# GpSimd's order in a cross attention: integers of the weights and the movement of the next tile

## The chip, the cores and the metric

One Trainium2 chip, 8 cores, each running the same program on its own data. The time is the device time of the slowest core in microseconds (us). Nothing is exchanged between the cores. Of a core, five engines matter: TensorE (PE; PEld is its weight load), VectorE (DVE), ScalarE (ACT), GpSimd (POOL) and SyncE (SP), which only issues DMAs here.

## The reference

A decoder of two layers over x of 2 x 2048 x 512 and a context of 2 x 77 x 512. The part that matters:

```python
x = x + _L0_attn_ref(_layernorm(x), Wq, Wk, Wv)          # q_hat * (sum over tokens of k_hat * v) / 2048
x = x + _L0_xattn_ref(_layernorm(x), ctx, ctx, mask, ...) # 16 heads of 32, 77 keys, causal
x = x + _L0_ffn_ref(_layernorm(x), w1, b1, w2, b2)        # weights rounded to -1, 0, 1; activations to 8 bits
...                                                       # layer 1: another attention, cross attention, experts

def weight_quant(w):
    scale = 1.0 / jnp.clip(jnp.mean(jnp.abs(w)), 1e-05)
    q = jnp.clip(jnp.round(w * scale), -1.0, 1.0) / scale
```

The attention of layer 0 gives each token its normalised query times one vector of 512 numbers for the whole sequence (`gf`). So its result is a product of two tensors, which is added to x when the cross attention reads the tile.

## The kernel before

Cores 0 to 3 hold the first sequence, cores 4 to 7 the second. In layer 0 each core works through all 16 tiles (TB) of 128 tokens. A phase is a block with a program for each engine; between two phases all engines meet. The change lies in `l0_cross_attention`, whose instructions carry the prefix `x_`.

Every engine's program there is a list of pairs (lag, stage) given to `run_stages`: in loop step i it calls each stage in the order of the list for tile i - lag. So the order of the list is the order of an engine's queue. An engine works strictly in that order; `reached` waits until another engine has counted up to tile t, and `freed` waits until a buffer that alternates between two tiles is free.

What one tile passes through:

- GpSimd `move` (L488): `moved = q_hat * gf`, 128x512.
- VectorE `statistics`: adds `moved` to x (L518), statistics (L521) and mean and variance (L525), with a tiny copy (L63) ahead of two of these. GpSimd `layernorm_scale` (L494, L496): the root, `rstd`. VectorE `normalise` (L531): `xn`.
- TensorE turns `xn` (L710), ScalarE takes the high half (`xh`, L674), VectorE the low half (`low_xn`, L538), TensorE makes the queries (L731), ScalarE keeps them (L654).
- TensorE: scores in two halves (L751, L755; the second half waits for the exponentials of the first). VectorE `tops` (L547): the negated maxima of 4 heads an instruction, two instructions a half. ScalarE: 16 exponentials (L665).
- VectorE `divide(0)` and `divide(1)`: reciprocals of 8 sums (L556) and the division of 8 heads (L558), 128x616; each division counts up `probs_ready`.
- TensorE turns the probabilities (L768: `turn_first` waits for the first division, the rest for the second), ScalarE copies them (L685), TensorE mixes the values (L781), ScalarE and VectorE split the result (L692; `low_a`, L567), TensorE projects it (L721), VectorE `residual` adds it to x (L573).

Beside that, the weights of the feed-forward network are prepared in 8 chunks of 128x2048, one a step from step 2 to 9: VectorE `round_weights` clips, scales and rounds in two passes (L593, L595) and counts up `scaled`; GpSimd `integers_of_weights` (L502) turns the chunk into bf16 integers. Their reader is the next phase. From step 10 on, VectorE also works ahead on the next layer norm and quantisation of 8 tiles (`early`, L600 to L638), and GpSimd on its roots (L409).

VectorE's list, in words: `low_xn` (lag 1), `tops` of the first half (2), `round_weights` (2), the early work (10 to 12), `residual` (4), `statistics` (0), `tops` of the second half (2), `normalise` (0), the two divisions (2), `low_a` (3). ScalarE's: queries kept, `xh`, copies and exponentials in turns, `low_a`'s high half last. GpSimd's list is the one that is changed:

```python
run_stages(pool, [(0, move), (0, layernorm_scale), (2, chunk(integers_of_weights)), (AHEAD + 1, early(roots))])
```

So `move` of tile i + 1 is issued right behind the integers of step i, and the integers of step i right behind the root of tile i, which waits for VectorE's mean and variance of that tile.

Of the kernel before, what the change touches and what calls it, by code (L numbers as in the profile page):

```python
# [8 lines left out]
ALU = mybir.AluOpType  # L9
# [10 lines left out]
TB = S // P  # L20
# [16 lines left out]
def run_stages(eng, stages, n=TB):  # L37

    for i in range(n + max(lag for lag, _ in stages)):
        for lag, stage in stages:  # L40
            if 0 <= i - lag < n:
                stage(i - lag, (i - lag) % 2)


def reached(eng, sem, t, k=1, per=1):

    eng.wait_ge(sem, t * per + k)


def freed(eng, sem, t, k=1, per=1, back=2, n=TB):  # L50

    t = min(t - back, n - 1)
    if t >= 0:
        eng.wait_ge(sem, t * per + k)
# [345 lines left out]
def two_norms(nc, pool, r, v, eps, minus_half, done, t):  # L400


    r = [r[:, n:n + 1] for n in range(ROOTS)]
    steps = [(r[0], v, eps[:], ALU.add), (r[1], r[0], minus_half[:, 0:1], ALU.pow), (r[2], v, r[1], ALU.mult),
             (r[3], r[2], r[1], ALU.mult), (r[4], r[3], eps[:], ALU.add), (r[5], r[4], minus_half[:, 0:1], ALU.pow)]
    for n, (out, a, b, op) in enumerate(steps):
        if n:
            reached(pool, done, t, n, ROOTS)
        nc.gpsimd.tensor_tensor(out, a, b, op).then_inc(done, 1)  # L409


def l0_cross_attention(nc, d, x, q_hat, gf, x0, ffn, ident, identb, ones, minus_half, eps, consts):


    with ExitStack() as ctx:
        ph = Phase(nc, ctx, "x0")
        WQ, WO = range(2)
        moved = ph.sb("moved", [P, 2, D])
# [45 lines left out]
        def early(stage):  # L464

            return lambda t, p: stage(t, p) if t < EARLY else None
# [10 lines left out]
        AHEAD = 10  # L477

        def chunk(stage):

            return lambda t, p: stage(t) if t < FFN_CHUNKS else None

        @block.gpsimd
        def _(pool):
            def move(t, p):

                freed(pool, x_moved, t)
                nc.gpsimd.tensor_tensor(moved[:, p], q_hat[:, t], gf[:], ALU.mult).then_inc(moved_ready, 1)  # L488

            def layernorm_scale(t, p):  # L490

                reached(pool, mv_ready, t)
                freed(pool, xn_ready, t)
                nc.gpsimd.tensor_tensor(var_eps[:, p:p + 1], mv[:, p, 1:2], eps[:], ALU.add).then_inc(var_ready, 1)  # L494
                reached(pool, var_ready, t)
                nc.gpsimd.tensor_tensor(rstd[:, p:p + 1], var_eps[:, p:p + 1], minus_half[:, 0:1],  # L496
                                        ALU.pow).then_inc(rstd_ready, 1)

            def integers_of_weights(u):

                pool.wait_ge(scaled, u + 1)
                nc.gpsimd.tensor_scalar(ffn.ternary(u), ffn.raw(u), -ROUND, 1.0, ALU.add, ALU.mult).then_inc(w_ready, 1)  # L502

            def roots(t, p):

                reached(pool, new_mv_ready, t)
                freed(pool, rounded, t)
                two_norms(nc, pool, new_rs[:, p], new_mv[:, p, 1:2], eps, minus_half, root_ready, t)

            nc.gpsimd.memset(ones16[:], 1.0).then_inc(ones_made, 1)  # L510
            run_stages(pool, [(0, move), (0, layernorm_scale), (2, chunk(integers_of_weights)), (AHEAD + 1, early(roots))])

        @block.vector
        def _(dve):
# [2249 lines left out]
```

## Time and profile before

| | us |
|---|---|
| median of 3 runs (1096.59 to 1098.36) | 1098.07 |
| profiled execution, whole | 1097.0 |
| its span on the slowest core (core 3) | 1095.2 |
| spans of the 8 cores | 1086.3 to 1095.2 |
| granted TensorE clock, by core | 0.954 to 0.962 |
| busy: PE, DVE, ACT, POOL | 967.0, 762.1, 648.2, 364.4 |

The profile is one execution, seen on its slowest core. Times are us from the start of the span. A row of a timeline gives the start, the duration, the engine, the line, the operation, output <- inputs, the shape and the count; in brackets stands the idle time before it and what ended it. An instruction starts up to 0.1 us before the one ahead of it has ended, as VectorE and TensorE are pipelined. The first cross attention lies between about 167 and 385 us.

### The profile page before, as it was taken

Reading aid. Unit: us, or ns where it says so; the run is one execution under the profiler, and the core shown is the slowest. Engines: PE = TensorE matmul, PEld = TensorE weight load, DVE = VectorE, ACT = ScalarE, POOL = GpSimd, SP = SyncE. Lnnn points to the kernel's source line nnn. Section 1 sums busy time; section 2 is a strip of 40 time slices with the busy share of each in tenths; the row PEclk is TensorE's granted clock in tenths of the full one; section 3 lists DMA queues with packets and bytes.
Section 4 is the critical chain, followed back from the end, with each engine's and each line's share of the span. In section 5 each row is a group of like instructions: output and inputs, shape, how many; then the busy total and the mean of one; then the engine's idle time right before and its main releaser. Section 6 shows DMA issues by size and latency. Waiting matters only on the chain. (4 is left out here: it accounts for less than half of the span.)

```text
span 1095.2 us, 25271 instructions; the slowest of 8 cores (1086.3 to 1095.2 us)
## 1 busy us (share of the span) xinstructions
PE 967.0 (88%) x9835; PEld 651.4 (59%) x9835; DVE 762.1 (70%) x1565; ACT 648.2 (59%) x1422; POOL 364.4 (33%) x636
## 2 busy tenths in 40 slices
PE   4999985899999848988869999999999995998996
PEld 1454444666666414444447778777777663577885
DVE  4435426999898636799837888888888874556553
ACT  3334372676777538888947657666666532327663
POOL 2333433222343126788730122322222233232000
PEclk9999997999999879999989999999999995899999
DMA  8400800000000060000020000100000001514550
GB/s 274 155 2 20 288 1 1 2 2 1 2 2 3 1 202 1 1 1 1 1 84 2 2 2 3 40 2 3 2 2 2 2 2 34 185 40 154 193 157 37
DMA packets 13455, 52.25 MB, mean 48 GB/s; under 512 B 2635, under 2 KB 2891, under 8 KB 10008
## 3 DMA queue, kind: packets, MB, share of 16 engines
q1 hardware_dynamic: 12904, 47.49, 13.1%
q10 hardware_dynamic: 432, 3.15, 0.9%
q8 instruction: 79, 1.29, 0.5%
q14 instruction: 40, 0.33, 0.1%
HBM read 49.58 MB, written 1.05 MB: 46 GB/s over the span
## 5 line engine op out<-in xcount | busy, mean ns | idle before, releaser
L665 ACT ACTIVATE x_probs<-x_banks,x_ntop 128x77 f32<-128x77 f32 x256 | 79.1, 336 | 28.0 <-DVE x_ntop L547 28.0
L1127 PE MATMUL f_banks<-store_first,f_qxT 128*128 128x512 bf16 x128 | 41.9, 411 | 24.2 <-ACT f_qxT L1063 24.2
L1137 PE MATMUL f_banks<-store_store,f_qhT 128*128 128x512 bf16 x256 | 57.9, 379 | 2.3 <-DVE all_x L1048 1.5
L2277 DVE TENSOR_TENSOR store_store<-store_store 128x1024 bf16<-128x1024 f32 x30 | 37.2, 1241 | 28.1 <-ACT store_store L2355 28.0
L1012 DVE SCALAR_TENSOR_TENSOR f_hid<-f_banks,store_scale,f_b 128x512 f32<-128x512 f32 x64 | 45.3, 745 | 15.9 <-DMA f_b<-in_b_f 11.2
L665 ACT ACTIVATION_READ_ACCUMULATOR x_probs<-x_banks,x_ntop 128x1 f32 x256 | 55.3, 216 | 0.0
L1872 PE MATMUL a_banks<-a_xh,store_wh 128*128 128x128 bf16 x512 | 50.5, 222 | 3.2 <-ACT a_v L1706 1.8
L2607 PE MATMUL l_banks<-all_x,store_store 128*128 128x256 bf16 x384 | 48.2, 276 | 4.2 <-DVE all_x L2333 3.2
L1872 PE MATMUL a_banks<-a_xl,store_wh 128*128 128x128 bf16 x512 | 50.3, 222 | 0.0
L1872 PE MATMUL a_banks<-a_xh,store_wl 128*128 128x128 bf16 x512 | 50.2, 221 | 0.0
L356 PE MATMUL a_banks<-a_wh,a_xl 128*128 128x512 bf16 x192 | 50.2, 384 | 0.0
L356 PE MATMUL a_banks<-a_wh,a_xh 128*128 128x512 bf16 x192 | 50.2, 384 | 0.0
L356 PE MATMUL a_banks<-a_wl,a_xh 128*128 128x512 bf16 x192 | 49.7, 382 | 0.0
L1019 DVE TENSOR_REDUCE f_ah<-f_hid 128x1 f32<-128x2048 f32 x16 | 36.6, 2285 | 15.9 <-ACT f_hid L1075 15.4
L768 PE MATMUL x_banks<-all_ident,x_probs 128*77 128x128 f32 x256 | 38.3, 283 | 10.0 <-DVE x_probs L558 10.0
L685 ACT COPY x_pT<-x_banks 77x512 f32<-77x512 f32 x64 | 35.2, 591 | 19.7 <-PE x_banks L768 19.7
L1075 ACT ACTIVATE f_hid<-f_hid 128x2048 f32<-128x2048 f32 x16 | 30.6, 1910 | 25.1 <-DVE f_hid L1012 25.1
L1137 PEld LDWEIGHTS f_banks<-store_store,f_qhT 128*128 128x128 bf16 x256 | 24.9, 98 | 32.3 <-DVE all_x L1048 1.6
L2607 PEld LDWEIGHTS l_banks<-all_x,store_store 128*128 128x128 bf16 x384 | 37.6, 99 | 10.0 <-DVE all_x L2333 4.0
L494 POOL TENSOR_TENSOR x_var_eps<-x_mv,all_eps 128x1 f32<-128x1 f32 x16 | 3.0, 189 | 117.4 <-DVE x_mv L525 117.4
L236 DVE TENSOR_SCALAR l_q_hat<-a_banks,a_rnorm 128x512 f32<-128x512 f32 x16 | 12.0, 751 | 42.9 <-POOL a_rnorm L207 42.9
L1559 DVE TENSOR_TENSOR store_memory<-a_banks,store_memory 32x132 f32<-32x132 f32 x128 | 36.8, 288 | 6.7 <-PE a_banks L1852 3.6
(419 smaller groups left out, 2906.2 us busy)
## 6 DMA issues: line engine op xcount, KB each, us to landing
store_store<-in_w_f SPq DMA_DIRECT2D x32, 512.0 KB, 3.5
store_store<-in_w_f SPq DMA_DIRECT2D x8, 1024.0 KB, 16.4
all_x<-in_x SPq DMA_DIRECT2D x16, 256.0 KB, 3.2
store_store<-in_w_x SPq DMA_DIRECT2D x4, 1024.0 KB, 10.2
store_store<-in_w_a ACTq DMA_DIRECT2D x3, 1024.0 KB, 11.0
store_store<-in_w_x0q SPq DMA_DIRECT2D x1, 1024.0 KB, 8.3
store_store<-in_w_x0k SPq DMA_DIRECT2D x1, 1024.0 KB, 11.3
store_store<-in_w_x0v SPq DMA_DIRECT2D x1, 1024.0 KB, 13.5
```

The costliest lines, as they stand in the source:

```text
L356: mm = nc.tensor.matmul(bank, s[:, p, c, :], half[:, j, c, :], start=n + c == 0, stop=n == 2 and c == DC - 1)
L665: e = nc.scalar.activation(probs[:, p, h], psS(j)[:, n], ACT.Exp, bias=ntop[:, p, h:h + 1], accum_out=total[:, p, h:h + 1])
L685: nc.scalar.copy(pT[:, g % 2].rearrange("k n t -> k (n t)"), psP(g)).then_inc(pT_ready, 1)
L768: mm = nc.tensor.transpose(psP(g)[:, n * P:(n + 1) * P], probs[:, p, g * HC + n, :], ident[:])
L1012: nc.vector.scalar_tensor_tensor(out=hid[:, p, cols], in0=psH(n), scalar=ffn.scale[:, t:t + 1], in1=b1[:, cols], op0=ALU.mult, op1=ALU.add ...
L1019: nc.vector.tensor_reduce(ah[:, p, 0:1], hid[:, p], AX_X, ALU.max, apply_absolute_value=True).then_inc(toph_ready, 1)
L1127: mm = nc.tensor.matmul(psH(n), qxT[:, p, c, :], ffn.up(c)[:, n * D:(n + 1) * D], start=c == 0, stop=c == DC - 1)
L1137: mm = nc.tensor.matmul(psY, qhT[:, p, c, :], ffn.down(c), start=c == 0, stop=c == FC - 1)
L1559: nc.vector.tensor_tensor(block, psM[r, :, g], block, ALU.add).then_inc(m_ready, 1)
L1872: mm = nc.tensor.matmul(bank[:, j * P:(j + 1) * P], w[:, weight, c, j * P:(j + 1) * P], s[:, p, c, :], start=n + c == 0, stop=n == 2 and c ...
L2277: nc.vector.tensor_tensor(wl[:, r].rearrange("p w c t -> p (w c t)"), raw[:, r], wh[:, r].rearrange("p w c t -> p (w c t)"), ALU.subtract) ...
L2607: mm = nc.tensor.matmul(psE(j), w[:, r, 1, j], s[:, g % 2], start=f == 0 and n == 0, stop=f == FC - 1 and n == 2, skip_group_check=True)
```

## The change

GpSimd's list is put in another order. `move` of tile 0 is issued ahead of the loop, and those of tiles 1 and 2 in steps 0 and 1, behind a wait for `normalise` of tile 0 and 1 (`first_moves`). From step 2 on, `next_move` waits for the second division of tile i - 2 and then moves tile i + 1. The integers of weights stand first in a step: they wait for the rounding of their chunk alone, no longer behind the root of tile i. The instructions, their number and their data stay as they were.

```diff
-            def move(t, p):
+            def move(t):
 
                 freed(pool, x_moved, t)
-                nc.gpsimd.tensor_tensor(moved[:, p], q_hat[:, t], gf[:], ALU.mult).then_inc(moved_ready, 1)
+                nc.gpsimd.tensor_tensor(moved[:, t % 2], q_hat[:, t], gf[:], ALU.mult).then_inc(moved_ready, 1)
+
+            def first_moves(t, p):
+
+                if t < 2:
+                    reached(pool, xn_ready, t)
+                    move(t + 1)
+
+            def next_move(t, p):
+
+                if t + 3 < TB:
+                    reached(pool, probs_ready, t, 2, 2)
+                    move(t + 3)
...
-            run_stages(pool, [(0, move), (0, layernorm_scale), (2, chunk(integers_of_weights)), (AHEAD + 1, early(roots))])
+            move(0)
+            run_stages(pool, [(2, chunk(integers_of_weights)), (0, layernorm_scale), (AHEAD + 1, early(roots)),
+                              (0, first_moves), (2, next_move)])
```

## Rows read from the trace of the kernel before

**Rows 1.** Stretches of time: busy us and count of each engine, granted clock, DMA share.

```profile
core 3: us, PE busy (x) PEld busy (x) DVE busy (x) ACT busy (x) POOL busy (x), PEclk, DMA share, GB/s
165.00:182.00 17.00, 8.48 (x70) 6.48 (x68) 8.60 (x19) 1.71 (x3) 5.38 (x8) 0.68 0.00 1
...
206.25:281.72 75.47, 68.72 (x793) 47.50 (x792) 73.78 (x114) 52.84 (x234) 24.08 (x24) 1.00 0.01 2
281.72:356.00 74.28, 73.79 (x842) 50.02 (x841) 64.13 (x161) 57.57 (x257) 26.35 (x57) 1.00 0.01 2
```

**Rows 2.** Timeline of VectorE, step 5.

```profile
218.83 0.86 DVE L547 TENSOR_REDUCE x_ntop<-x_banks 128x4 f32<-128x308 f32 x2
...
220.92 1.23 DVE L595 TENSOR_SCALAR store_store<-store_store 128x2048 f32<-128x2048 f32 x1
222.06 0.68 DVE L573 TENSOR_TENSOR all_x<-x_banks,all_x 128x512 f32<-128x512 f32 x1
222.66 0.68 DVE L518 TENSOR_TENSOR all_x<-all_x,x_moved 128x512 f32<-128x512 f32 x1
...
224.39 0.86 DVE L547 TENSOR_REDUCE x_ntop<-x_banks 128x4 f32<-128x308 f32 x2
225.34 2.12 DVE L531 TENSOR_SCALAR x_xn<-all_x,x_mv,x_rstd 128x512 f32<-128x512 f32 x1
...
227.60 1.64 DVE L558 TENSOR_TENSOR x_probs<-x_probs,x_inv 128x616 f32<-128x616 f32 x1
```

**Rows 3.** Timeline of GpSimd, the same step.

```profile
225.28 1.90 POOL L502 TENSOR_SCALAR store_store<-store_store 128x2048 bf16<-128x2048 f32 x1
227.14 1.44 POOL L488 TENSOR_TENSOR x_moved<-l_q_hat,l_gf 128x512 f32<-128x512 f32 x1
```

**Rows 4.** Timeline of VectorE, step 13, without a weight chunk.

```profile
316.19 0.85 DVE L547 TENSOR_REDUCE x_ntop<-x_banks 128x4 f32<-128x308 f32 x2
...
322.43 0.83 DVE L547 TENSOR_REDUCE x_ntop<-x_banks 128x4 f32<-128x308 f32 x2
323.45 0.55 DVE L531 TENSOR_SCALAR x_xn<-all_x,x_mv,x_rstd 128x512 f32<-128x512 f32 x1 [0.18 <-POOL x_rstd L496]
...
324.14 0.80 DVE L558 TENSOR_TENSOR x_probs<-x_probs,x_inv 128x616 f32<-128x616 f32 x1
325.51 0.20 DVE L556 RECIPROCAL x_inv<-x_total 128x8 f32<-128x8 f32 x1 [0.57 <-ACT x_probs L665]
...
327.66 0.85 DVE L547 TENSOR_REDUCE x_ntop<-x_banks 128x4 f32<-128x308 f32 x2
```

**Rows 5.** Timeline of VectorE in two later phases, beside GpSimd instructions.

```profile
466.40 0.15 DVE L63 COPY all_carried<-all_minus_half 128x1 f32<-128x1 f32 x1
...
645.26 0.95 DVE L1587 TENSOR_TENSOR a_a<-a_a,a_from_memory 128x512 f32<-128x512 f32 x1
```

**Rows 6.** Timeline of GpSimd: step 13, and the two places of rows 5.

```profile
326.12 1.55 POOL L488 TENSOR_TENSOR x_moved<-l_q_hat,l_gf 128x512 f32<-128x512 f32 x1
...
465.47 1.90 POOL L923 TENSOR_SCALAR f_qh<-f_hid 128x2048 bf16<-128x2048 f32 x1
...
644.51 1.15 POOL L1339 TENSOR_TENSOR store_first<-store_store,store_first 128x512 bf16<-128x512 f32 x1
```

**Rows 7.** Timeline of VectorE, steps 0, 2 to 4 and 11.

```profile
171.71 1.48 DVE L531 TENSOR_SCALAR x_xn<-all_x,x_mv,x_rstd 128x512 f32<-128x512 f32 x1 [0.94 <-POOL x_rstd L496]
...
190.46 1.64 DVE L558 TENSOR_TENSOR x_probs<-x_probs,x_inv 128x616 f32<-128x616 f32 x1
...
194.27 0.86 DVE L547 TENSOR_REDUCE x_ntop<-x_banks 128x4 f32<-128x308 f32 x2 [0.62 <-PE x_banks L755]
...
199.17 0.83 DVE L547 TENSOR_REDUCE x_ntop<-x_banks 128x4 f32<-128x308 f32 x2
...
206.25 0.86 DVE L547 TENSOR_REDUCE x_ntop<-x_banks 128x4 f32<-128x308 f32 x2
...
301.83 1.76 DVE L558 TENSOR_TENSOR x_probs<-x_probs,x_inv 128x616 f32<-128x616 f32 x1
```

**Rows 8.** Timeline of TensorE, step 2: the turning of tile 2.

```profile
190.69 0.60 PE L710 MATMUL x_banks<-all_ident,x_xn 128*128 128x128 f32 x4
```

## The prediction, made before the change was run

> **What bounds the kernel now.** I read four views in this order: the stretches of time (which engine is full where the change lies), VectorE's timeline over one tile, GpSimd's beside it, and then places elsewhere in the trace where the two engines overlap. The first cross attention runs from about 167 us to 385 us. Its steady tiles with a weight chunk (loop steps 4 to 9) fill 75.47 us, 12.58 us a step, and VectorE is busy for 73.78 us of that; TensorE is idle for 75.47 - 68.72 = 6.75 us, 1.12 us a step. In the steps after them TensorE is busy 73.79 of 74.28 us, so there it sets the pace [rows 1]. VectorE's timeline shows what it spends: the first division takes 1.64 us and `normalise` 2.12 us [rows 2], while from step 12 on, with nothing large beside them, the same forms take 0.80 and 0.55 us [rows 4]. Both long cases lie beside a GpSimd instruction: `normalise` (225.34) beside the integers of weights (225.28 to 227.18), the division (227.60) beside `move` (227.14 to 228.58) [rows 2, 3]. Each ends a fixed time after GpSimd: 227.46 is 0.28 behind 227.18, 229.24 is 0.66 behind 228.58. So these two forms stand still until GpSimd's instruction is over, then run.
>
> Not every form does. The carry copy L63, 0.15 us long, ran and ended while 0.8 us of a 1.90 us GpSimd instruction of exactly the integers' form was left [rows 5, 6]. A sum of two SBUF tensors of 128x512, the form of `statistics` L518, took 0.95 us beside GpSimd's L1339 and ended at 646.21, 0.55 behind its end at 645.66 [rows 5, 6]. It also holds the other way: `move` at 326.12 took 1.55 us, ending 1.12 us behind the second division that was running when it came [rows 4, 6]. And moves behind the second division do not slow the work there: the next `tops` starts at 327.66, 2.15 us behind the reciprocal at 325.51, with that move running from 326.12 to 327.67 beside `low_a` and `low_xn` [rows 4, 6].
>
> The loop that sets a step of 12.58 us (first `tops` at 206.25 and at 218.83, [rows 2, 7]) is: first `tops` (218.83) to the end of the first division (229.24), 10.41 us, and from there TensorE's turning of that half and the next scores, 2.17 us, to the next `tops`.
>
> **The change, part by part (steps 4 to 9).** Nothing is added or removed; 16 moves and 8 integer passes change places, no DMA is among them.
> - `move` leaves the first division: 1.64 - 0.80 = 0.84 us of VectorE a step. Behind the second division it has until the next L518, over 4 us (the chunk's two passes alone take 2.5), for 1.4 to 1.55 us of work. Its new wait on that division stands last in GpSimd's step: behind it are only the integers of the next chunk, which come later anyway. Cost nothing.
> - The integers leave `normalise`: 2.12 - 0.55 = 1.57 us. They start instead when L595 ends (222.15, with 0.1 us that I allow for the release) and hold GpSimd until 224.15. The residual L573 is already running from 222.06; L518 (222.66) is caught. By the 0.55 us above it ends at 224.70 instead of 223.34, **1.36 us later**; I take 1.3.
> - VectorE's own sum is then 12.58 - 0.84 - 1.57 + 1.3 = 11.5 us. But the second `tops` pass (224.39) is queued behind L518 and moves late by 1.3 us, and what follows it runs on ScalarE: in step 13 the second reciprocal comes 3.08 us behind the second `tops` (322.43 to 325.51), waiting 0.57 us for the exponentials, and the next step's first `tops` 2.15 us behind that [rows 4]. So the new step is (224.39 - 218.83) + 1.3 + 3.08 + 2.15 = **12.1 us**. Over the first division: `normalise` ends about 8.4, the division 9.3 us into the step, plus 2.17 = 11.5, no longer last. TensorE needs 11.47 (316.19 to 327.66). Late next is thus the exponentials' chain, and the gain is 0.5 us a step, 6 x 0.52 = **3.1 us**, not the 1.1 us that TensorE would allow.
>
> **The start (steps 0 to 3).** Here the pipeline fills and every delay is on the path.
> - Step 0: `normalise` takes 1.48 us beside `move` of tile 1 [rows 7]; that move now waits for its end. 1.48 - 0.55 = **0.93 us**. Step 1 frees as much again, but the turning of tile 1 stands behind tile 0's queries on TensorE: nothing.
> - Step 2 has no residual, so L518 is what starts 0.09 us before L595 ends, gets there first and is not caught; GpSimd waits 0.6 us for it, and the root of tile 2, queued behind the integers, is late by 0.8 us, against 1.57 saved. The first division of tile 0 ended at 190.46 + 1.64 = 192.10 [rows 7]; it would come at 190.3 or so without the 0.93, and the turning can start at 190.69 + 0.45 at the earliest, behind TensorE's turning of tile 2 [rows 8]. Gain **1.0 us**.
> - Step 3: `tops` to second `tops` is 4.90 us (194.27 to 199.17) [rows 7], unchanged. With 3.08 + 2.15 behind it this gives 10.1; over the later root and the first division 10.3. Before it was 206.25 - 194.27 = 11.98. Gain **1.7 us**.
>
> **The end (steps 10 to 15).** TensorE bounds; only one place counts: in step 11 the second division is caught by `move` (1.76 us) [rows 7], 0.96 us more than alone; TensorE works on older input meanwhile and should hide half of it. From step 12 on a move spans the same time as now. Gain **0.4 us**.
>
> Sum: 0.93 + 1.0 + 1.7 + 3.1 + 0.4 = **7.1 us**. The profiled execution took 1097.0 us (span 1095.2), which gives 1089.9; the median of the runs lies 1.07 higher, so I predict 1098.07 - 7.1 = **1091.0 us**. Nothing behind this stage is tied to absolute time: the next stage begins with all engines together, so I carry the whole gain through. The clock is the loose part: from 165 to 182 us the granted clock is 0.68 [rows 1], a mix of the lower and the full level; if the rise stays where it is in time, work brought forward is done at the lower level and half of the 0.93 us goes, twice: 1.0 us less.
>
> **A rule against the change.** The row of L63 shows a copy that is not held up by GpSimd. The Trainium skill, "SBUF — State Buffer", section "SBUF: two separate sides", says that VectorE and GpSimd take a shared pair of ports exclusively for a whole instruction, and that an fp32 SBUF-to-SBUF copy is among VectorE's forms that want it. By that the carry copies of steps 2 and 3 would stand behind the integers, and the sum would be rival 3's.
>
> **The rivals.**
> 1. The integers do not catch L518 in steps 4 to 9 (they start over 0.4 us later than I think). For: the trace has no integers that start on a release by VectorE, so 0.1 us is an assumption. Against: `normalise` (225.34) and the integers (225.28) both start at once when they are let go [rows 2, 3]. Then TensorE's 11.47 holds, 6 x 1.1 = 6.6 instead of 3.1: 10.6 us, **1087.5 us**. Chance 0.12.
> 2. L518 is held for longer, 1.8 us or more, and the late second `tops` eats the steady gain: only the other 4.0 us are left, **1094.1 us**. Against: L1587's 0.55. Chance 0.08.
> 3. The carry copies are caught: statistics of tiles 2 and 3 come 1.8 us late, and the 1.0 + 1.7 us of these steps go: 4.4 us, **1093.7 us**. Against: L63's row. Chance 0.04. (By the skill's rule named above.)
> 4. The stage gets shorter but the time does not: the metric is the slowest of 8 cores, and their spans lie 8.9 us apart (the profile table above); another clock grant on one core returns the gain. **1097 us**. Chance 0.07.
> 5. Slower: TensorE, in the fill of the pipeline, is given the lower level for longer because its bursts there are shifted. Place: steps 0 to 3, where 165 to 182 has 0.68 and the later stretches 1.00 [rows 1]. A step of TensorE is 11.47 us of work, and at half the clock it costs up to as much again. It decides from 5 us more at that level than now (then 2 us of gain are left); with one whole step the sum is -7.1 + 11.5 = 4.4 us slower, **1102.5 us**. Against: its idle gaps only shrink. Chance 0.05.
>
> **How the numbers follow.** Forecast 0.64. Faster by over 0.2% (2.2 us, about what a measurement can tell): the forecast and rivals 1 to 3, 0.88; within 0.2%: rival 4, 0.07; slower: rival 5, 0.05. The range reaches from rival 1 less half a microsecond, 1087.0, past rivals 2 and 3 with the clock's 1.0 us to 1096.0; rivals 4 and 5 are left out.
>
> **What the new profile would show.** First division 0.80 and `normalise` 0.55 us in every step; L502 starting within 0.1 us of L595's end in steps 4 to 9; L518 at about 2.0 us there and 0.68 in steps 2 and 3; an idle time of 0.6 to 0.7 us before the second reciprocal, released by ScalarE; steps of 12.1 us; TensorE idle some 0.6 us a step. L518 at 0.68 with steps of 11.5 speaks for rival 1, over 2.5 us for rival 2; L63 over 1 us for rival 3; a lower granted clock before 206 us for rival 5. I am wrong if the exponentials' chain does not set the step.

## The result and the profile after

| | before | after |
|---|---|---|
| median of 6 runs, us | 1097.40 (1095.99 to 1098.85) | 1092.55 (1091.84 to 1094.16) |
| ratio with 95% interval | | 0.9959 [0.9947, 0.9971] |
| profiled execution, its span, us | 1097.0, 1095.2 | 1092.45, 1090.6 |
| spans of the 8 cores, us | 1086.3 to 1095.2 | 1081.7 to 1090.6 |

The change takes off 4.5 us by the ratio (3.2 to 5.8), 4.85 by the medians. The forecast was 7.1: the direction and the range held, the size was too large. In some executions the cores of one die show a lower granted clock and a longer time (one of e7: 0.81 and 1211.39 us, where others have 0.96 and 1082); ratios and medians leave these out. The slowest core is core 3 in both profiles. I go from the steady steps, which came out as worked out, to the start, which did not.

**Steps 4 to 9.** VectorE's timeline of the kernel after, core 3, step 5 and the next `tops`; it answers to [rows 2]:

```profile
219.78 0.85 DVE L561 TENSOR_REDUCE x_ntop<-x_banks 128x4 f32<-128x308 f32 x2
...
221.87 1.23 DVE L609 TENSOR_SCALAR store_store<-store_store 128x2048 f32<-128x2048 f32 x1
223.01 0.69 DVE L587 TENSOR_TENSOR all_x<-x_banks,all_x 128x512 f32<-128x512 f32 x1
223.61 2.01 DVE L532 TENSOR_TENSOR all_x<-all_x,x_moved 128x512 f32<-128x512 f32 x1
...
226.60 0.83 DVE L561 TENSOR_REDUCE x_ntop<-x_banks 128x4 f32<-128x308 f32 x2
227.62 0.55 DVE L545 TENSOR_SCALAR x_xn<-all_x,x_mv,x_rstd 128x512 f32<-128x512 f32 x1 [0.18 <-POOL x_rstd L508]
...
228.31 0.80 DVE L572 TENSOR_TENSOR x_probs<-x_probs,x_inv 128x616 f32<-128x616 f32 x1
229.69 0.20 DVE L570 RECIPROCAL x_inv<-x_total 128x8 f32<-128x8 f32 x1 [0.58 <-ACT x_probs L679]
```

GpSimd's beside it, answering to [rows 3]:

```profile
223.18 1.90 POOL L514 TENSOR_SCALAR store_store<-store_store 128x2048 bf16<-128x2048 f32 x1 [3.17 <-DVE store_store L609]
...
230.81 1.27 POOL L488 TENSOR_TENSOR x_moved<-l_q_hat,l_gf 128x512 f32<-128x512 f32 x1 [3.23 <-DVE x_probs L572]
```

L532 is the L518 of before. `normalise` and the first division have their short times, 0.55 and 0.80 us. The integers start 0.08 us behind the end of the rounding (223.18 against 221.87 + 1.23) and catch L532, which ends at 225.62, 0.54 us behind their end at 225.08. The step is 6.82 us from first to second `tops`, 3.09 from there to the second reciprocal, and 2.15 to the next first `tops`: 12.06. The last two stretches are those of [rows 4].

Stretches of time, core 3 after: three in the start and, last, the six steps (the 75.47 us of [rows 1]). Columns as in [rows 1]; the number behind POOL is the granted clock.

```profile
182.00:188.00 6.00, 2.81 (x20) 1.73 (x19) 5.58 (x10) 2.69 (x17) 1.71 (x1) 0.70 0.00 0
195.00:200.00 5.00, 3.70 (x40) 2.62 (x42) 4.89 (x11) 3.51 (x18) 1.89 (x1) 0.81 0.01 3
200.00:206.00 6.00, 6.00 (x68) 5.62 (x61) 3.50 (x8) 3.63 (x19) 2.34 (x4) 0.59 0.00 0
...
207.72:280.06 72.34, 69.03 (x793) 47.34 (x792) 66.70 (x114) 51.99 (x234) 23.16 (x24) 1.00 0.01 2
```

The first three of the kernel before:

```profile
182.00:188.00 6.00, 2.82 (x27) 2.13 (x25) 5.80 (x12) 3.00 (x19) 0.68 (x2) 0.85 0.00 0
195.00:200.00 5.00, 3.72 (x59) 2.69 (x58) 4.90 (x10) 3.63 (x21) 0.59 (x2) 1.00 0.01 3
200.00:206.00 6.00, 4.32 (x55) 3.57 (x52) 5.74 (x8) 4.73 (x20) 3.43 (x3) 1.00 0.01 3
```

Six steps take 72.34 us instead of 75.47, and TensorE is idle for 3.31 us of them, 0.55 a step.

**Steps 0 to 3.** In all three stretches of the start TensorE's clock on core 3 is lower than before. To take out where a core's span begins, I measure from the last VectorE instruction of the phase before (it makes `gf`) to the first `tops` of a step. The times are differences of starts in VectorE's timelines of each core:

| us | before, 8 cores | after, cores 0, 2, 4 to 7 | after, core 1 | after, core 3 |
|---|---|---|---|---|
| to `tops` of step 2 | 16.17 to 16.62 | 15.63 to 15.94 | 15.33 | 16.10 |
| step 2 | 12.08 | 11.04 | 11.02 | 11.81 |
| step 3 | 11.98 | 11.40 | 13.01 | 13.02 |
| to `tops` of step 4 | 40.23 to 40.69 | 38.08 to 38.39 | 39.36 | 40.93 |
| a step, 4 to 9 | 12.58 | 12.05 | 12.06 | 12.06 |
| steps 10 and 11 | 22.99 | 22.33 | 22.32 | 22.32 |
| to `tops` of step 12 | 138.69 to 139.14 | 132.66 to 133.01 | 134.06 | 135.62 |

The start was to give 3.6 us. Six cores gained 1.9 to 2.5, one 0.9, and core 3, the slowest of this execution, lost 0.6. TensorE's timeline of core 3 after, around the second scores of step 3, shows why:

```profile
197.85 0.31 PE L765 MATMUL x_banks<-l_bias,x_ones 1*128 1x308 bf16 x2 [1.30 <-ACT x_probs L679]
198.09 1.40 PE L769 MATMUL x_banks<-l_keys,x_qT 64*128 64x154 f32 x8
...
200.43 0.61 PE L745 MATMUL x_banks<-x_xh,l_wh 128*128 128x128 bf16 x4
200.83 0.63 PE L745 MATMUL x_banks<-x_xl,l_wh 128*128 128x128 bf16 x4
```

The same place before:

```profile
197.40 0.31 PE L751 MATMUL x_banks<-l_bias,x_ones 1*128 1x308 bf16 x2 [1.28 <-ACT x_probs L665]
197.64 0.80 PE L755 MATMUL x_banks<-l_keys,x_qT 64*128 64x154 f32 x8
...
198.94 0.40 PE L731 MATMUL x_banks<-x_xh,l_wh 128*128 128x128 bf16 x4
199.18 0.39 PE L731 MATMUL x_banks<-x_xl,l_wh 128*128 128x128 bf16 x4
```

Behind an idle time of the same length (1.30 and 1.28 us) TensorE runs at its lower level (1.2 GHz) after, at full speed (2.4 GHz) before: eight score matmuls take 1.40 us instead of 0.80, and groups of four for the queries start 0.40 to 0.43 us apart instead of 0.24 to 0.22. The twelve groups take 4.8 us instead of 2.7, and here nothing stands ahead of them that would hide it.

**What of this reaches the time.** To `tops` of step 12 the cores gained 3.2 (core 3) to 6.3 us (core 5). The span of a core also moves with the rest of the program: core 3's is 4.6 us shorter, 1.4 more than it gained up to there, and core 6's only 0.3 us (1089.1 to 1088.8), though it gained 6.1. What moves the rest by so much is not known, so the 4.5 us are not the gain of this stage on any one core.

### The profile page after: what moved, and what is told of

The parts are those of the page before. It is cut to its first block and busy times, and to the rows that moved or that the text cites. A ratio compares the mean times of both kernels' runs of the same rounds, so it can differ in the third digit from the quotient of the medians.

```text
span 1090.6 us, 25285 instructions; the slowest of 8 cores (1081.7 to 1090.6 us)
## 1 busy us (share of the span) xinstructions
PE 972.4 (89%) x9835; PEld 655.3 (60%) x9835; DVE 747.3 (69%) x1565; ACT 648.2 (59%) x1422; POOL 363.6 (33%) x636
## 5 line engine op out<-in xcount | busy, mean ns | idle before, releaser
L1141 PE MATMUL f_banks<-store_store,f_qxT 128*128 128x512 bf16 x128 | 42.3, 415 | 0.0
L2369 ACT CAST store_store<-store_store 128x1024 bf16<-128x1024 f32 x32 | 33.4, 1046 | 11.6 <-PE l_banks L2621 11.6
## 6 DMA issues: line engine op xcount, KB each, us to landing
store_store<-in_w_a ACTq DMA_DIRECT2D x3, 1024.0 KB, 12.1
store_store<-in_w_x0k SPq DMA_DIRECT2D x1, 1024.0 KB, 11.4
```

The source lines that it names most:

```text
L1141: mm = nc.tensor.matmul(psH(n), qxT[:, p, c, :], ffn.up(c)[:, n * D:(n + 1) * D], start=c == 0, stop=c == DC - 1)
L2369: nc.scalar.copy(wh[:, r].rearrange("p w c t -> p (w c t)"), raw[:, r]).then_inc(wh_ready, 1)
```

## The experiments

Two questions: what each half of the change is worth in the steady steps (e1 to e3, e9), and whether TensorE's clock took the missing gain of the start (e4 to e8). Diffs are against the kernel after, except in e5. The distances of the table above are used again: "start" is from `gf` to the first `tops` of step 4.

**e1: the moves alone.** The integers stand behind the root of the tile again.

```diff
-            run_stages(pool, [(2, chunk(integers_of_weights)), (0, layernorm_scale), (AHEAD + 1, early(roots)),
+            run_stages(pool, [(0, layernorm_scale), (2, chunk(integers_of_weights)), (AHEAD + 1, early(roots)),
                               (0, first_moves), (2, next_move)])
```

> Half of the change: the moves behind the second division, the integers of weights left behind the root of the tile, beside normalise. Theory A (an instruction of VectorE that reads two SBUF tensors, or scales one, stands still until a GpSimd pass that came first is over; a step is set by whichever is last of VectorE's sum, the exponentials' chain and TensorE): first division 0.80 us, normalise still 2.12, L518 0.68; the step over the first division is 12.58 - 0.84 = 11.7 us, shorter than the changed kernel's 12.06, since L518 and with it the second tops are not late. 6 x 0.84 = 5.0 us in the steady steps, about 1 in the others: ratio to before 0.994 to 0.996. Theory B (the order matters only by how much GpSimd work overlaps VectorE; each caught form costs the same wherever it is): this half brings less than the whole change, 6 x 0.84 x 0.52 / 1.04 = 2.5 us, ratio 0.9975.

Measured: 0.9949 [0.9933, 0.9965], median 1089.87 us. Steps 4 to 9 take 11.74 us on every core, starts 37.8 to 40.8. VectorE's timeline, core 3, step 5:

```profile
222.15 0.68 DVE L532 TENSOR_TENSOR all_x<-all_x,x_moved 128x512 f32<-128x512 f32 x1
...
224.82 2.12 DVE L545 TENSOR_SCALAR x_xn<-all_x,x_mv,x_rstd 128x512 f32<-128x512 f32 x1
...
227.08 0.80 DVE L572 TENSOR_TENSOR x_probs<-x_probs,x_inv 128x616 f32<-128x616 f32 x1
```

The loop over the first division is that of before less its 0.84 us: 12.58 - 0.84 = 11.74. So this half alone makes a steady step 0.32 us shorter than the whole change does. The two intervals overlap; as times of the kernel the two are not told apart, as steps they are.

**e2: the integers alone.** They stand first; `move` of tile i + 1 is in every step behind the roots, without its new wait.

```diff
+            def move_ahead(t, p):
+
+                if t + 1 < TB:
+                    move(t + 1)
...
-                              (0, first_moves), (2, next_move)])
+                              (0, move_ahead)])
```

> The other half: the integers first in a step, the moves as before right behind the root of the tile and without a new wait. Theory A: L518 about 2.0 us, then the move catches normalise (1.8 us or so instead of 0.55); first division 0.80; it ends near 10.25 us into the step, plus 2.17 gives a step of 12.4 us: 1 us in the steady steps, ratio 0.998 to 1.000. Theory B: 2.5 us, ratio 0.9975.

Measured: 0.9978 [0.9964, 0.9992], median 1094.11 us. The step is 12.44 us, L518 (here L537) 2.01, the division 0.80, `normalise` 1.48: freed from the integers, it is now caught by the move. VectorE and then GpSimd, core 3, step 5:

```profile
223.79 2.01 DVE L537 TENSOR_TENSOR all_x<-all_x,x_moved 128x512 f32<-128x512 f32 x1
...
227.81 1.48 DVE L550 TENSOR_SCALAR x_xn<-all_x,x_mv,x_rstd 128x512 f32<-128x512 f32 x1 [0.19 <-POOL x_rstd L513]
```

```profile
227.74 1.27 POOL L488 TENSOR_TENSOR x_moved<-l_q_hat,l_gf 128x512 f32<-128x512 f32 x1
```

The start is 38.3 us on four cores and 40.5 to 40.7 on four, so half of the cores gain 1.9 us there. The two halves do not add up: 0.84 and 0.14 us a step alone, 0.52 together, since the late second `tops` sets the step once the division is short.

**e3: the integers behind the sum.** GpSimd also waits until L518 of its tile is over; nothing else is changed.

```diff
                 pool.wait_ge(scaled, u + 1)
+                reached(pool, x_moved, u + 2)
```

> The changed kernel with one more wait: the integers of a chunk also wait for L518 of the same step. Theory A: L518 back to 0.68 us, the integers run beside the statistics and the second tops, which GpSimd does not hold up; the root of the tile comes 0.8 us later, normalise 0.55; the exponentials' chain is 5.6 + 3.1 + 2.15 = 10.8, TensorE's 11.47 us sets the step. 6 x 0.6 = 3.5 us below the changed kernel, ratio to before 0.992 to 0.993. Rival (the late root takes L518's place as the delay): the step stays 12.0 and the ratio 0.996.

Measured: 0.9918 [0.9895, 0.9941], median 1086.62 us; this one is apart from the kernel after. VectorE's timeline, core 4:

```profile
216.43 0.86 DVE L562 TENSOR_REDUCE x_ntop<-x_banks 128x4 f32<-128x308 f32 x2 [0.18 <-PE x_banks L770]
...
220.26 0.68 DVE L533 TENSOR_TENSOR all_x<-all_x,x_moved 128x512 f32<-128x512 f32 x1
...
223.82 0.55 DVE L546 TENSOR_SCALAR x_xn<-all_x,x_mv,x_rstd 128x512 f32<-128x512 f32 x1 [0.97 <-POOL x_rstd L508]
...
227.63 0.86 DVE L562 TENSOR_REDUCE x_ntop<-x_banks 128x4 f32<-128x308 f32 x2 [0.17 <-PE x_banks L770]
```

GpSimd's, the same step:

```profile
221.11 1.90 POOL L515 TENSOR_SCALAR store_store<-store_store 128x2048 bf16<-128x2048 f32 x1 [4.71 <-DVE all_x L533]
```

Between L533 and `normalise` stand only forms that are not held (statistics, carry copies, the second `tops` from PSUM), and the integers fit there. `normalise` waits 0.97 us for the root, and that costs nothing: the step is 11.20 us, and each first `tops` now waits for TensorE. So TensorE's own step is 11.20 here, not the 11.47 that I read from step 13. Both steps have 133 recorded matmuls; why step 13 takes 0.27 us longer is not shown. The start is as in the kernel after (38.1 to 40.9).

**e9: the integers in two passes**, placed as in the kernel after.

```diff
-                nc.gpsimd.tensor_scalar(ffn.ternary(u), ffn.raw(u), -ROUND, 1.0, ALU.add, ALU.mult).then_inc(w_ready, 1)
+                for half in (slice(0, F // 2), slice(F // 2, F)):
+                    nc.gpsimd.tensor_scalar(ffn.ternary(u)[:, half], ffn.raw(u)[:, half], -ROUND, 1.0, ALU.add,
+                                            ALU.mult).then_inc(w_ready, 1)
```

> The changed kernel with each integer pass as two of 1024 columns, one behind the other. Theory A (who comes first holds the other off until its instruction ends, and no longer): the first half runs from L595's end, 0.95 us; L518 gets through behind it and ends about 0.4 us late instead of 1.35, then the second half waits for L518. L518 takes 1.1 us, the step is 12.06 - 0.9 = 11.2 us, TensorE's own: ratio 0.991 to 0.993. Rival (a queued GpSimd instruction goes first again, the engine keeps its hold): L518 stays at 2.0 us or more, the step at 12.1.

Two executions of this kernel took 1085.09 and 1087.46 us, too few for a ratio. The trace, core 6, VectorE and then GpSimd:

```profile
220.80 1.15 DVE L534 TENSOR_TENSOR all_x<-all_x,x_moved 128x512 f32<-128x512 f32 x1
```

```profile
220.37 2.48 POOL L515 TENSOR_SCALAR store_store<-store_store 128x1024 bf16<-128x1024 f32 x2 [3.18 <-DVE store_store L611]
```

L518 takes 1.15 us instead of 2.01, and the step is 11.20 on all cores. The one that comes second is held until the running instruction is over, not until the engine is done: VectorE gets in between the two passes, and the pair takes 2.48 us instead of 1.90, as the second pass waits in turn.

**e4: the first moves without their wait** for `normalise`.

```diff
                 if t < 2:
-                    reached(pool, xn_ready, t)
                     move(t + 1)
```

> The changed kernel, but the moves of tiles 1 and 2 do not wait for normalise of tiles 0 and 1, as before. Normalise of tile 0 1.48 us instead of 0.55. If that 0.93 us is a gain at all, the ratio is 0.9965 or so, 0.0008 above the changed kernel's 0.9959. If TensorE's clock took it back (the queries of tile 0 ran longer at the lower level: 5.1 us against 4.4), nothing moves: 0.9959, and the first tops comes at the same distance from the start of the phase (16.1 to 16.3 us behind L272).

Measured: 0.9969 [0.9952, 0.9985], not told apart from the kernel after. Neither outcome that was written down came as a whole: the first `tops` comes at 16.17 to 16.66, so up to there the wait is worth 0.5 us on a typical core, but the whole start is 37.3 us on four cores, shorter than on any core of the kernel after, and 38.9 to 40.4 on the others. Step 3 took 10.15 us on four cores, 11.4 on two and 13.0 on two, all with the same instructions. The stretch from 198 to 204 us tells them apart; core 0 (10.15), then core 2 (13.0):

```profile
198.00:204.00 6.00, 5.77 (x84) 4.81 (x74) 5.13 (x13) 4.95 (x21) 3.15 (x4) 1.00 0.01 3
```

```profile
198.00:204.00 6.00, 6.00 (x66) 5.27 (x65) 4.40 (x11) 3.04 (x17) 3.29 (x4) 0.51 0.00 0
```

In both cores the second scores stand behind the same idle time of 1.28 us. So with the same order of work the level of the clock decides what step 3 takes.

**e5: extra matmuls in the kernel before.** TensorE multiplies weights into banks that are overwritten before anybody reads them: 9 times behind the small matmul that sums the weights at the start of step 0, 3 ahead of the first queries, 12 and 5 in its idle time ahead of the second scores of steps 2 and 3. The computation stays whole.

```diff
+            def warm(n, bank):
+
+                w = x0.wh[:, WQ, 0]
+                for _ in range(n):
+                    nc.tensor.matmul(bank, w[:, 0:P], w, start=True, stop=True)
...
+                if t == 0:
+                    warm(3, psV)
...
+                        if t < 2:
+                            pe.wait_ge(mean_ready, 1)
+                            warm(*((12, psV), (5, psY))[t])
                         reached(pe, exp_ready, t, 2, DC)
...
+                warm(9, psV)
```

> The kernel before, with extra matmuls whose result nobody reads (9, 3, 12 and 5 of 128x512 bf16) in TensorE's idle times of steps 0, 2 and 3, ahead of its waits. They add work and change no result. Theory A (the start of the phase is lost to TensorE's lower clock level behind its idle times): the queries of tiles 0 and 1 run at the full level, 0.22 us for four instead of 0.43 for half of them, 2 to 3 us less; ratio to before 0.997 to 0.998. If the extra matmuls are just late work: ratio 1.000 to 1.002.

Measured: 0.9992 [0.9976, 1.0008], nothing. The clock is 1.00 in all three stretches on core 3, and the start is 40.2 us on five cores, as before, and 0.7 to 1.5 us longer on three. The gain of 2 to 3 us that I expected is a miss. On those three the extra matmuls did not keep the clock up: it is 0.50 from 192 to 198 us on core 4, 0.57 from 205 to 209 on core 0, and on core 5, right behind two waits for VectorE of 1.1 us each:

```profile
193.00:199.00 6.00, 6.00 (x40) 3.70 (x39) 4.36 (x7) 4.25 (x20) 0.00 (x0) 0.50 0.00 0
```

TensorE's timeline, core 3:

```profile
180.54 0.66 PE L710 MATMUL x_banks<-all_ident,x_xn 128*128 128x128 f32 x4 [1.20 <-DVE x_xn L531]
...
192.43 1.10 PE L779 MATMUL x_banks<-all_ident,x_probs 128*77 128x128 f32 x8 [1.12 <-DVE x_probs L558]
```

Where the clock held, the faster TensorE only waits longer for VectorE's two held instructions. In the kernel before, the lower level lay hidden behind the waits that the change removes.

**e6: the same matmuls in the kernel after.**

> The changed kernel with the same extra matmuls. Theory A: here the queries of tiles 0, 1 and 2 had some 5.1, 3.1 and 4.4 us at the lower level; at the full level the start brings the 3.6 us that were predicted against e5, and the difference to e5 is 6.5 to 7.5 us: ratio to before 0.990 to 0.992. Rival (the roots of tiles 2 and 3, late behind the integers, took the start's gain): the difference to e5 is 4.9 us as without them, ratio 0.993 to 0.994.

Measured: 0.9898 [0.9876, 0.9920], median 1084.77 us. Steps 2 and 3 take 10.15 us on all 8 cores, the start is 34.6 us on every one, and `tops` of step 12 comes at 129.2 to 129.3. Stretches of core 3, and TensorE ahead of the second scores of step 3:

```profile
195.00:200.00 5.00, 4.95 (x80) 4.35 (x81) 4.09 (x12) 3.64 (x20) 2.86 (x3) 1.00 0.01 3
200.00:206.00 6.00, 6.00 (x52) 3.32 (x50) 5.97 (x9) 4.98 (x21) 2.23 (x2) 1.00 0.00 0
```

```profile
193.17 1.24 PE L742 MATMUL x_banks<-l_wh 128*128 128x512 bf16 x5
194.63 0.31 PE L776 MATMUL x_banks<-l_bias,x_ones 1*128 1x308 bf16 x2 [0.22 <-ACT x_probs L679]
194.87 0.80 PE L780 MATMUL x_banks<-l_keys,x_qT 64*128 64x154 f32 x8
```

Against e5 the change is worth 0.94% or 10.3 us by the ratios, 138.7 - 129.2 = 9.5 us by the traces, up to step 12 (the two intervals alone would allow 6 to 14): more than the 6.5 to 7.5 expected here and than the 7.1 of the prediction. By place: 1.9 (steps 0 and 1), 1.9 (step 2), 1.8 (step 3), 3.2, 0.7.

**e8: only the 5 matmuls of step 3**, in the kernel after.

```diff
+                        if t == 1:
+                            pe.wait_ge(mean_ready, 1)
+                            warm(5, psY)
                         reached(pe, exp_ready, t, 2, DC)
```

> The changed kernel with the 5 extra matmuls of step 3 alone, in TensorE's idle 1.3 us ahead of the second scores of tile 1. Theory A: if the fall of the clock in step 3 comes from that idle time, the queries of tile 2 run at the full level and the step takes 10.15 us on every core, as in e6, not 11.4 to 13.0; step 2 stays at 11.0 to 11.8. 1.3 to 2.9 us less: ratio to before 0.993 to 0.995. Rival (the clock falls in step 3 by what came in steps 0 to 2, not by the idle time): steps of 11.4 to 13.0 us stay, ratio 0.996.

Measured: 0.9931 [0.9911, 0.9951], an interval that just touches that of the kernel after; the traces are clearer. Step 3 takes 10.15 us on all 8 cores, step 2 stays at 11.0 to 11.8, the start is 36.5 to 38.0. Five matmuls whose result nobody reads, 1.24 us in an idle time of about that length, take away both the 1.25 us that six cores lost in step 3 and the 2.9 us that two lost. That the clock falls in step 3 only with the idle time ahead of L765 is thereby shown. That this idle time is not enough by itself, the kernel before and four cores of e4 show.

**e7: e3 with the matmuls of e6.**

> Extra matmuls and the integers behind L518 together, the best version by theory A: 3.5 us below e6, ratio 0.987 to 0.989. Rival (late roots): no better than e6.

Measured: 0.9869 [0.9844, 0.9894], median 1081.86 us, the shortest of all. Steps 2 and 3 take 10.46, steps 4 to 9 11.20 us; `tops` of step 12 comes at 124.7 to 124.8, 14 us earlier than before.

## Why the prediction was right in its direction and too large

**Steps 4 to 9: right.** The step was to be 12.1 and is 12.06; L518 about 2.0 and is 2.01; idle before the second reciprocal 0.6 to 0.7 and is 0.58, released by ScalarE; the gain of six steps 3.1, measured 3.2 us. The exponentials' chain sets the step: e3 and e9 take the late L518 away and the step falls to TensorE's. One bound was off: TensorE allows 11.20, not 11.47, so the whole change leaves 0.86 us a step instead of 0.6. The Trainium skill, "SBUF — State Buffer", section "SBUF: two separate sides", counts VectorE's instructions with two SBUF inputs among those that shut GpSimd out, and are shut out, for a whole instruction; L532's 2.01 us beside 1.90 us of integers, and 1.15 in e9, agree.

**The end: right, a little small.** 0.67 us instead of 0.4. I took half of the 0.96 us in step 11 to be hidden; of these, 0.59 came through (11.80 to 11.21 us), and step 10 gave the rest.

**The start: the step that failed.** "Step 0: 0.93", "Gain 1.0 us" in step 2 and "Gain 1.7 us" in step 3 make 3.6 us. In the kernel after, the six cores show about 0.5, 1.0 and 0.6 us for these three terms, core 3 shows 0.2, 0.3 and a loss of 1.0. With the extra matmuls all of it was there and more: 5.6 us in e6, though even there core 3's clock is 0.50 from 171 to 177 us. I had two opposite errors. First, step 1's "nothing" and step 2's 1.0 were too low. In e5, L710 waits 1.20 us for tile 1's `normalise`, so that delay counts as well as tile 0's once TensorE is quick; and the late root of tile 2 (`normalise` waits 0.77 us in e6) costs nothing, as step 2 falls by 1.9. Second, and larger, I kept TensorE's clock as [rows 1] had it; 1.0 us for it went into the range, nothing into the sum. Without VectorE's waits TensorE's chain is late next, and it runs partly at the lower level: step 3, forecast at 10.3, is 10.15 with the clock held (e6, e8), 11.40 on six cores without, 13.01 on two. On a typical core the clock took 3.6 us (38.2 against 34.6), on core 3 6.3. The two errors have opposite signs, so that the time still lies in the range is in part luck.

**The rivals.** Rival 5 named the place and the mechanism, a lower clock before 206 us, but put it at 0.05 and only as a case of 5 us or more beyond before. It is not all or nothing: it came in part on every core, and as most of it had been hidden before, the sum stayed a gain. "Its idle gaps only shrink" was no argument: the gap ahead of L765 stayed 1.3 us, and the clock fell there. The Trainium skill, "TensorE: Matmul & The Clock Gate", section "A second HAM failure mode: psum-queue depth-cycling", tells of short idle times between groups of matmuls that make the clock swing between its two levels; one such idle time, the 1.30 us at 197.85, and e8 agree in part, but behind 1.28 us in the kernel before the clock did not fall. Rival 1 fell with L518's 2.01, and so did rival 2, whose sign was over 2.5. Rival 3 fell with the copy, which is not held in step 2 (VectorE, core 3, beside GpSimd's integers from 186.29 to 188.56):

```profile
186.12 0.68 DVE L532 TENSOR_TENSOR all_x<-all_x,x_moved 128x512 f32<-128x512 f32 x1
186.84 0.15 DVE L63 COPY all_carried<-all_minus_half 128x1 f32<-128x1 f32 x1
```

So this copy of 128x1 was not held. The prediction took the rule as one for every fp32 copy; that section of the Trainium skill says of copies that they can contend, when their operands meet certain conditions. The same rows show that L532 got there first in step 2, as forecast: 0.68 us, and the integers wait for it, 2.27 us instead of 1.90. Of rival 4, that the slowest core may not show the gain, a part came true: it is core 3 that had the longest lower level, and its way to step 12 is 3.2 us shorter, a typical core's 6.0.

**Open.** Why behind the same idle time the clock held in the kernel before and on four cores of e4, and fell after, and why two cores stayed low for longer than six, is not settled. On core 3 the kernel before had had more of the full clock by then (0.85 against 0.70 from 182 to 188 us). That is not the reason in general, for on core 0 it had not, and the clock fell there too. Core 0 before:

```profile
182.00:188.00 6.00, 3.74 (x32) 3.18 (x33) 5.71 (x10) 3.69 (x25) 1.65 (x3) 0.74 0.00 0
195.00:200.00 5.00, 3.72 (x65) 3.15 (x65) 4.71 (x10) 3.63 (x20) 1.64 (x3) 1.00 0.00 0
```

Core 0 after:

```profile
182.00:188.00 6.00, 3.88 (x37) 3.46 (x38) 5.13 (x11) 3.69 (x25) 2.98 (x3) 0.78 0.00 0
195.00:200.00 5.00, 4.84 (x58) 3.97 (x59) 4.13 (x11) 3.63 (x21) 2.97 (x3) 0.66 0.00 0
```

Which of the three earlier groups of extra matmuls brings the other 1.9 us of steps 0 and 1 and of step 2 was not tried one by one.

## What to carry to other kernels

Where two engines hold each other off, do not ask only where the long pass no longer hits, but which instruction it hits there and what is queued behind that one; the best of the places tried lies between forms that are not held, even though a wait is needed to keep it there (e3: 11.20 us a step against 12.06), and a pass cut in two does much of the same (e9). Price the halves of a change apart, for here one half alone gave a shorter steady step than both. And where a pipeline fills, a wait that is taken from one engine hands the path to TensorE at the clock that it has there: read the granted clock of that stretch on several cores, and try filling its idle time with matmuls once the other waits are gone, since the same filling was worth nothing before and 6.7 us (0.9959 against 0.9898) after.

## What was not expected of the hardware

- The same idle time of 1.3 us ahead of the same matmuls left the clock at full speed in one kernel and at half in another; 1.24 us of matmuls in it kept it up on all 8 cores (e8).
- With identical instructions and data flow, cores of one execution took 10.15, 11.4 or 13.0 us for the same step (e4), at a granted clock of 1.00 or of 0.51 behind the same idle time.
- A hold lasts for one instruction of the other engine: cutting a 1.90 us pass in two cut the held sum from 2.01 to 1.15 us.
